# Row maxima of a stage kept in the PSUM bank of its last scores

### What is the reference?

```python
xn = layernorm(x)                         # x: 2 x 1024 x 256
q = (xn @ Wq)                             # 16 heads of 16
c_kv = xn @ Wkv_down
k, v = c_kv @ Wk_up, c_kv @ Wv_up
q, k = with_rope(q), with_rope(k)         # 12 of the 16 dimensions
scores = where(causal, -inf, q @ k.T / 4)
attention = softmax(scores) @ v
# ffn: blocks of 128 quantized to fp8 and back, for xn and weight
out = x + attention + dequantized(xn) @ dequantized(weight).T
```

### Which lines change?

`max` writes its result into the first words of the bank that held the stage's last scores (in VectorE's order), and `high` and `low` read it there. That bank counts as free after `low`, no longer after the reduction of its scores. In VectorE's list `high` and `low` stand nearer to `max`.

```diff
-    prod.2 sum.1 value.2 val.2 sum.2 qinv.w prod.3 s.0.0.0 value.3 s.0.0.1 sum.3 s.1.0.0 s.1.0.1 s.3.0.0 max.0 s.3.0.1
-    s.2.1.0 high.0 scale.1 s.2.1.1 low.0 s.3.1.0 s.3.1.1 s.2.0.1 s.2.0.0 val.3 qinv.1 unfit xscale.0 max.1 s.4.0.0
-    s.4.0.1 high.1 wt low.1 s.5.2.1 s.5.2.0 amax.2 s.4.1.0 s.4.1.1 s.4.2.0 s.4.2.1 scale.2 s.5.0.0 s.5.0.1 s.5.1.0
-    s.5.1.1 xscale.1 max.2 inv.0 high.2 ot.0 low.2 s.6.3.0 s.6.3.1 amax.3 s.6.1.0 s.6.1.1 qinv.2 s.6.0.0 s.6.0.1
+    prod.2 sum.1 value.2 val.2 sum.2 qinv.w prod.3 s.0.0.0 value.3 s.0.0.1 sum.3 s.1.0.0 s.1.0.1 max.0 s.3.0.0 high.0 low.0 s.3.0.1
+    s.2.1.0 scale.1 s.2.1.1 s.3.1.0 s.3.1.1 s.2.0.1 s.2.0.0 max.1 val.3 high.1 qinv.1 unfit low.1 xscale.0 s.4.0.0
+    s.4.0.1 wt s.5.2.1 s.5.2.0 amax.2 s.4.1.0 s.4.1.1 s.4.2.0 s.4.2.1 scale.2 s.5.0.0 s.5.0.1 s.5.1.0
+    s.5.1.1 max.2 xscale.1 high.2 inv.0 low.2 ot.0 s.6.3.0 s.6.3.1 amax.3 s.6.1.0 s.6.1.1 qinv.2 s.6.0.0 s.6.0.1
...
-    dve_drains = count(dve_steps, "peak", "xt", "turn", "s", *small_kinds)
+    last_of = {s: [e for e in dve_steps if e[0] == "s" and stage_of(e[1]) == s][-1] for s in range(len(STAGES))}
+
+    def frees(e):
+
+        if e[0] == "low":
+            return last_of[e[1]]
+        return None if e in last_of.values() else e
+
+    dve_drains = count([frees(e) or ("held",) for e in dve_steps], "peak", "xt", "turn", "s", *small_kinds)
...
+        def stage_max(s):
+
+            return ps[:, bank(last_of[s]), 0:STAGES[s][1] * HG].rearrange("p (a h) -> p a h", h=HG)
...
-                        axis=AX.X, op=ALU.max).then_inc(dve_drained, 1)
+                        axis=AX.X, op=ALU.max).then_inc(stage_reduced if e in last_of.values() else dve_drained, 1)
...
-                    nc.vector.tensor_reduce(shift[:, tiles, :], block_max[:, tiles, :, :], axis=AX.X, op=ALU.max,
+                    dve.wait_ge(stage_reduced, max_at[e[1]] + 1)
+                    nc.vector.tensor_reduce(stage_max(e[1]), block_max[:, tiles, :, :], axis=AX.X, op=ALU.max,
                                             negate=True).then_inc(max_ready, 1)
...
-                    nc.vector.tensor_scalar(stage_shifts(s, 0), shift[:, stage_slice(s), :], 1.0 / SHIFT_ONE, None,
-                                            ALU.mult)\
+                    nc.vector.tensor_scalar(stage_shifts(s, 0), stage_max(s), 1.0 / SHIFT_ONE, None, ALU.mult)\
                         .then_inc(shift_high, 1)
...
-                    nc.vector.scalar_tensor_tensor(stage_shifts(s, 1), shift[:, stage_slice(s), :], 1.0 / SHIFT_ONE,
+                    nc.vector.scalar_tensor_tensor(stage_shifts(s, 1), stage_max(s), 1.0 / SHIFT_ONE,
                                                    stage_shifts(s, 0), ALU.mult, ALU.subtract)\
-                        .then_inc(shift_low, 1)
+                        .then_inc(dve_drained, 1)
...
-                    pe.wait_ge(shift_low, low_at[s] + 1)
+                    drained(pe, last_of[s])
```

More of the change, by code:

```diff
@@ L181, in build @@
     high_at = {e[1]: n for e, n in count(dve_steps, "high").items()}
-    low_at = {e[1]: n for e, n in count(dve_steps, "low").items()}
     inv_at = {e[1]: n for e, n in count(dve_steps, "inv").items()}
@@ L253, in build @@
         block_max = sb("block_max", [P, TILES, HG, CHUNKS])
-        shift = sb("shift", [P, TILES, HG])
         probs = sb("probs", [P, PR, HG, CW])
@@ L297, in build @@
             sem, ("s_filled", "t_filled", "act_drained", "dve_drained"))
-        max_ready, shift_high, shift_low, pv_done = map(sem, ("max_ready", "shift_high", "shift_low", "pv_done"))
+        max_ready, shift_high, pv_done = map(sem, ("max_ready", "shift_high", "pv_done"))
+        stage_reduced = sem("stage_reduced")
         o_drained = [sem(f"o_drained{s}") for s in range(len(STAGES))]
@@ L805, in _ @@
                     tiles = stage_slice(e[1])
-                    dve.wait_ge(dve_drained, max(n for e2, n in dve_drains.items()
-                                                 if e2[0] == "s" and e2[1] in range(tiles.start, tiles.stop)) + 1)
-                    nc.vector.tensor_reduce(shift[:, tiles, :], block_max[:, tiles, :, :], axis=AX.X, op=ALU.max,
+                    dve.wait_ge(dve_drained, max([n + 1 for e2, n in dve_drains.items() if e2[0] == "s" and
+                                                  e2[1] in range(tiles.start, tiles.stop) and e2 != last_of[e[1]]]))
+                    dve.wait_ge(stage_reduced, max_at[e[1]] + 1)
+                    nc.vector.tensor_reduce(stage_max(e[1]), block_max[:, tiles, :, :], axis=AX.X, op=ALU.max,
                                             negate=True).then_inc(max_ready, 1)
```

### What does the profiler show before the change?

One profiled execution on the slowest core, in us unless ns is written; L12 is line 12 of the kernel. 1 busy time (PEld: TensorE's weight loads), 2 busy tenths in 40 slices (PEclk: granted clock), 3 DMA queues, 4 the chain that ended last, 5 costly groups with the idle time before them and its releaser, 6 DMA issues.

```text
span 62.7 us, 1903 instructions; the slowest of 8 cores (62.0 to 63.1 us)
## 1 busy us (share of the span) xinstructions
PE 55.0 (88%) x683; PEld 35.0 (56%) x683; DVE 48.0 (77%) x156; ACT 39.0 (62%) x68; POOL 40.3 (64%) x83
## 2 busy tenths in 40 slices
PE   2998999947999999989899996999699999999900
PEld 0334899927774666545425353843154677767900
DVE  3018999999999999998699999799976973305340
ACT  2922671155768927767878249999529977993000
POOL 4794506245699994999999704909996099970020
PEclk9999999999999999999999999999999999999999
DMA  0598700000000000000000000000100000000111
GB/s 0 103 370 184 242 10 0 0 0 5 0 0 0 10 0 5 0 0 10 0 0 0 0 10 0 0 5 0 42 10 0 0 0 10 0 0 0 42 42 42
DMA packets 2264, 1.79 MB, mean 29 GB/s; under 512 B 1232, under 2 KB 1872, under 8 KB 2256
## 3 DMA queue, kind: packets, MB, share of 16 engines
q1 hardware_dynamic: 2112, 1.49, 9.6%
q10 hardware_dynamic: 144, 0.20, 0.9%
HBM read 1.43 MB, written 0.26 MB: 27 GB/s over the span
## 4 chain that ended last, share of the span: by engine, by line
PE 57%; DVE 23%; DMA 6%; ACT 5%; issue 3%; POOLq 1%; DVEq 0%
PE ps L1056 13%; PE ps L900 8%; PE ps L983 7%; PE ps L1035 6%; DMA xs<-x 6%; PE ps L1090 5%; DVE stats L713 4%; DVE block_max L794 4%; ACT probs L657 4%; PE ps L1080 4%; PE ps L952 3%; PE ps L970 3%; PE ps L936 2%; PE ps L998 2%; DVE split L813 2%
## 5 line engine op out<-in xcount | busy, mean ns | idle before, releaser
L794 DVE TENSOR_REDUCE block_max<-ps 128x2 f32<-128x512 f32 (+1 forms) x40 | 23.6, 631 | 2.2 <-PE ps L983 1.9
L657 ACT ACTIVATE probs<-ps,exp_scale 128x1024 f32<-128x1024 f32 (+1 forms) x20 | 19.6, 1027 | 3.5 <-PE ps L1035 3.5
L1056 PE MATMUL ps<-probs,v_sb 128*17 128x128 f32 (+1 forms) x216 | 11.3, 312 | 0.0
L536 POOL TENSOR_TENSOR scaled<-xc,qinv 128x256 f32<-128x256 f32 x8 | 4.7, 612 | 5.2 <-DVE qinv L854 5.2
L900 PE MATMUL ps<-zeros_bf 128*128 128x256 bf16 x41 | 7.1, 276 | 0.8 <-ACT probs L657 0.8
L983 PE MATMUL ps<-qk 48*128 48x256 f16 (+1 forms) x80 | 7.4, 259 | 0.2
L1035 PE MATMUL ps<-qk 50*128 50x128 f16 (+1 forms) x108 | 7.3, 235 | 0.2
L523 POOL TENSOR_TENSOR xc<-xs,moments 128x256 f32<-128x256 f32 x8 | 4.7, 614 | 3.0 <-DVE moments L717 3.0
L411 POOL TENSOR_SCALAR raised<-raised 128x512 f32<-128x512 f32 (+1 forms) x4 | 4.9, 1246 | 2.2 <-ACT raised L643 2.2
L553 POOL TENSOR_TENSOR quantized<-summed,raised 128x256 f32<-128x256 f32 (+1 forms) x9 | 6.1, 697 | 0.4
L886 PE MATMUL ps<-zeros_bf 128*128 128x512 bf16 x13 | 5.2, 549 | 1.2 <-DVE zeros_bf L670 1.2
(11 more groups left out here) (121 smaller groups left out, 106.8 us busy)
## 6 DMA issues: line engine op xcount, KB each, us to landing
xs<-x SPq DMA_DIRECT2D x3, 256.0 KB, 5.3
xs<-x SPq DMA_DIRECT2D x2, 128.0 KB, 3.6
weights<-wqkv ACTq DMA_DIRECT2D x1, 192.0 KB, 3.9
out<-out_sb SPq DMA_DIRECT2D x3, 64.0 KB, 1.7
table_sb<-table SPq DMA_DIRECT2D x1, 112.0 KB, 5.3
w_sb<-wffn SPq DMA_DIRECT2D x1, 64.0 KB, 5.0
out<-out_sb SPq DMA_DIRECT2D x2, 32.0 KB, 1.5
```

What stands on the lines that cost most here:

```text
L657: nc.scalar.activation(probs[:, k % PR, :, 0:w].rearrange("p (g b) n -> p b g n", b=PAIR_HEADS), ps[:, low:high + 1:high - low, 0:PAIR_HEA ...
L794: nc.vector.tensor_reduce(block_max[:, i, bank_heads(b), u], words(e, PAIR_HEADS * n * P).rearrange("p (h n) -> p h n", h=PAIR_HEADS), axi ...
L1056: ins = nc.tensor.matmul(ps[32 * h:32 * h + VC, O_BANK, at:at + n * P], v_sb[:, j + m, h, :], probs[:, k % PR, h, m * n * P:(m + 1) * n * ...
```

### How long did it take before?

| what | value |
|---|---|
| median of 3 runs | 64.89 us (64.73 to 64.97) |
| span of the profiled execution, slowest core | 63.1 us by the view of the cores (core 4); 62.7 us on the page, which gives 62.0 to 63.1 for the eight cores |
| PE busy | 55.0 us, 88% |
| DVE busy | 48.0 us, 77% |
| ACT busy | 39.0 us, 62% |
| POOL busy | 40.3 us, 64% |
| chain that ended last | PE 57%, DVE 23%, DMA 6%, ACT 5%, issue 3% |
| mean granted TensorE clock of the cores | 0.984 to 1.000 |

### Did it help?

Run time went up by 1.7%.

The changed kernel took 65.99 us (median of 4 runs, 65.83 to 66.10) beside 64.93 us for the kernel before (median of 4): a ratio of 1.0169, 95% interval 1.0139 to 1.0198. It is slower by 1.1 us, where 0.3 us was forecast. In some executions the cores of one die show a lower granted clock and the time is longer; all ratios here compare executions without that, while the medians printed beside them are over all executions, so a ratio need not be the quotient of two medians.

The account below looks back on a forecast made before the run. VectorE and TensorE handing work through three score banks, about 18 to 46 us, was taken as the bound; 0.3 + 0.3 + 0.3 - 0.5 = +0.4 us made 64.89 into 65.3, forecast as 65.2 us, range 64.2 to 66.0.

Parts of the forecast that it names:

- GpSimd stretches `high` and `low`, and PSUM operands end that: VectorE beside GpSimd: `high` and `low` stretch to 0.768 and 0.647 us; with maxima in PSUM each takes 0.2 us.
- It saves 0.8 us in stage 1: Stage 1 on VectorE: `high` and `low` at 0.2 us each with maxima in PSUM save 0.8 us.
- About 0.5 us on the chain in stage 3: Before stage 3's shift transposes: 1.0 us saved on VectorE, about 0.5 us on the chain, as TensorE idled only 0.56 us.
- Stage 1 costs 0.3 us, at the next scores and at the shift transposes: Stage 1: `s.4.0` waits for `low`, 0.9 us; less the saving, `s.5.2` and the shift transposes slip by 0.3 us.
- Stage 2 costs 0.3 us: Stage 2: `s.6.3` now waits for `low`, which costs 0.3 us.
- Stage 0 costs 0.3 us: Stage 0: it hands its last score bank over 0.3 us later.
- Stage 4 hardly matters: Stage 4: the held bank was said to hardly matter and got no term in the sum.
- The strongest other way, fillers and waits for ScalarE absorb the late banks, and stage 3's 1.0 us counts in full (64.1 us): TensorE in stages 0 to 2 absorbs late banks, stage 3 gains 1.0 us: 64.1 us; faster by over 0.5% had chance 0.3.

### Why was the prediction wrong in its size?

The changed kernel took 65.99 us beside 64.93 us, 1.1 us more, where 0.3 us more was forecast. The main cause is that the last score bank of a stage comes free only after `low`, so the next scores wait. With the new order of VectorE's list alone the kernel took 1.0090 of before; with the banks held as well, and the maxima still in SBUF, 1.0349, so the holds cost 1.7 us. The maxima in PSUM take that back to 1.0169, a gain of 1.2 us that is too small for it. Most of the loss falls in stage 2: with stage 2 alone put back, its hold and its order, the kernel took 65.25 us, 0.9995 of before.

- *GpSimd stretches `high` and `low`, and PSUM operands end that*: right in stage 3, where `high` went from 0.768 to 0.18 us and `low` from 0.647 to 0.18 us with the same GpSimd additions beside them. The Trainium skill, page "SBUF — State Buffer", section "Who interferes with whom", states that VectorE and GpSimd share one pair of ports as an exclusive lock, and that a VectorE instruction with at most one SBUF input, outside the two-port modes, does not contend. The trace agrees as far as the PSUM side goes, with 0.18 us beside `summed`; `high` from SBUF has one SBUF input as well and took 0.77 us, and no run here shows in which mode it ran.
- *It saves 0.8 us in stage 1*: the size came out, but by luck. There `high` and `low` went from 0.54 and 0.59 to 0.18 and 0.19 us, and with the new order and the maxima in SBUF they took 0.17 and 0.20 us as well. It was the order that moved them ahead of GpSimd's next instruction, at 25.71 us in the changed kernel, and not PSUM.
- *About 0.5 us on the chain in stage 3*: right in kind, 0.72 us in size. With the change in stage 3 alone the kernel took 64.77 us, 0.9886 of before. The step took TensorE's idle 0.56 us as the room. From the start of the filler matmul to that of the transposes it was 0.84 us before and 0.12 us after, as the next matmul starts before the filler's 0.28 us are over. The filler in the kernel before (the transposes stand at 45.60):
```profile
44.76 0.28 PE L900 MATMUL ps<-zeros_bf 128*128 128x256 bf16 x1
```
- *Stage 1 costs 0.3 us, at the next scores and at the shift transposes*: 0.27 us at the transposes. `s.4.0`, which waits for the bank, came 0.81 us later still and `s.5.2` 0.61; 0.54 us was regained by the time of the transposes.
- *Stage 2 costs 0.3 us*: this term failed most, at 0.88 us. It was given stage 1's size and no working of its own, and did not ask what else stands inside the hold. In the new order `x_scale` does, which reads two operands in SBUF: it took 0.73 us and ended with a GpSimd instruction, where in the kernel before it and `high` stood like this beside the same GpSimd step:
```profile
34.83 0.29 DVE L860 TENSOR_TENSOR x_scale<-unit_scale,rstd 128x4 f32<-128x4 f32 x1
...
35.26 0.57 DVE L813 TENSOR_SCALAR split<-shift 128x8 f16<-128x8 f32 x1
```
The stall was now taken by `x_scale` in place of `high`, inside the hold. The order brought that about and not PSUM: with the new order and the maxima in SBUF `x_scale` took 0.65 us and `high` 0.18, without a hold, and 0.72 and 0.17 with one. With `x_scale` moved behind `low`, TensorE's wait for the bank fell from 0.82 to 0.30 us and the time from 1.0169 to 1.0106 of before. What was left, 0.37 us, is close to the forecast term. The Trainium skill, in the same section of "SBUF — State Buffer", states that a VectorE instruction with two SBUF inputs contends with a GpSimd instruction that reads SBUF. The trace agrees, with 0.73 us beside `quantized` and 0.16 us in stage 1, where it began at 25.69, just ahead of GpSimd's next instruction at 25.71.
- *Stage 0 costs 0.3 us*: 0.55 us. This term too had stage 1's size. The new order puts the reduction of the next scores, 0.68 us, between `max` and `high`, so the bank was held 1.22 us beyond its own reduction. The next scores start 0.55 us late, and behind them stands a fixed run of four filler matmuls, so the scores after them are as late. With stage 0 alone put back, hold and order, the kernel took 1.0037 of before (0.9987 to 1.0088), and the last matmul ended 0.56 us earlier in the trace.
- *Stage 4 hardly matters*: 0.27 us, since `ot.1` also waits for `low` there.
- *The strongest other way, fillers and waits for ScalarE absorb the late banks, and stage 3's 1.0 us counts in full (64.1 us)*: wrong. The four fillers of stage 0 passed its 0.55 us on whole. Of 0.55, 0.81, 0.88 and 0.27 us only 0.65 was regained outside stage 3, and stage 3 gave 0.72. Its sum was off as well: 1.0 us off 64.89 is 63.9, below the forecast's own range.

The prediction had no term for the new order by itself, which without a hold and with the maxima in SBUF took 65.91 us, 1.0090 of before. Two instructions of stage 2 stretch there (`x_scale` 0.65, `low` 0.59 us), and `attn`, VectorE's read of `ot.0`, whose bank the shift transposes take, now stands behind `low`. In the full change the hold and the order meet in the same wait, so their costs don't simply add.

The whole sum was 0.3 + 0.3 + 0.3 + 0 - 0.5 = +0.4 us; measured terms are 0.55 + 0.27 + 0.88 + 0.27 - 0.72 - 0.11 = +1.14 us in the trace, beside 1.06 us in the medians.

What stays open: what the holds would cost with the whole old order of VectorE's list, since of the runs only the one that changed stage 3 alone has a hold in the old order; and how much PSUM maxima in a bank that nobody waits for would give in all stages. Seven of the eight banks are in the rotations, and the eighth is the one in which `pv` accumulates. The Trainium skill, page "PSUM — Partial Sum Buffer", section "PSUM bank collisions raise a hardware error", states that two engines may not access one bank in the same quadrant of partitions at once; no run here shows it.

### What carries over to other kernels?

When a stall against another engine is taken off one instruction, by its operands or by its place in the list, look at its neighbours: here the stall moved to `x_scale`, the next one with two operands in SBUF. With the change in stage 3 alone, in the old order, it went from 0.15 to 0.39 us and cost nothing there; in stage 2 the new order took it from 0.29 to 0.73 us inside the hold. A buffer used as scratch is paid for at its next user, so ask for each use who comes next in the rotation: the scratch was free in the stage where the next user was the consumer of the scratch itself (0.7 us gained), and cost 0.3 to 0.9 us in every other. Size such a hold by all that stands in the issuing engine's list between the two ends of it: here a reduction of 0.68 us in stage 0 and a stretched `x_scale` of 0.73 us in stage 2.

### What did the runs show of the hardware that was not expected?

- Even an instruction on 128x4 elements can last as long as a whole GpSimd instruction beside it: `high` took 0.77 us from SBUF and 0.18 us from PSUM, beside the same `summed` additions.
- An idle time printed before a matmul understates the room ahead of it: 0.56 us was printed, and 0.72 us was gained.
- Small VectorE instructions with PSUM operands cost nearly what they cost in SBUF: `max` 0.195 beside 0.172 us at the median, `low` 0.193 beside 0.184 us.
